# Softmax attention with four float32r terms per head, head pairs in the two halves of the array, and the V product issued for two key tiles at a time

## The edit

Queries and keys are split into two float32r parts, so a head's contraction has 4 x 8 rows and one or two shift rows. The heads of a pair lie in partitions 0 to 33 and 64 to 97, and their matmuls alternate. One slot of maxima is now 512 keys of both heads of a pair. The V product of two key tiles is issued together at every second key tile, between the third and the fourth score, from a ring of 12 blocks of probabilities in place of 8. V is laid out once for all heads, with 9 columns each, so that no copy per unit is left. The loads into the float32r tile and the shift are issued by GpSimd, in pieces of eight rows for queries. All loops are unrolled.

```diff
-TERMS = 9
+TERMS = 4
 KROWS = TERMS * HD
+KMAX = KROWS + 1
 KFULL = KROWS + 2
+Q_LOADS = 2 * TERMS + 1
+K_LOADS = 4
+HALF = P // 2
+VC = HD + 1
-RING = 8
+RING = 12
-        arena = sb("arena", [P, 16384])
+        with nc.sbuf_tensor("arena", [P, 16384], F32) as arena:
+            pass
+        qk_rows = sb("qk_rows", [P, 16384], F32R)
...
         def max_matmuls(pe, s, u, slot):
...
+            pair, tile, block = slot // (TC * NC), slot // NC % TC, slot % NC
...
+            if slot >= 2 or u > 0:
+                pe.wait_ge(s["max_read"], u * SLOTS + (slot - 1))
...
+            for r in range(2):
+                j = 2 * pair + r
+                at_q = q_cols(u, j) + tile * P
+                at_k = k_cols(u, j) + block * BANK
+                mm = nc.tensor.matmul(bank(3 + 2 * (slot % 2) + r), QS[rows_of(j, KMAX), at_q:at_q + P],
+                                      KS[rows_of(j, KMAX), at_k:at_k + BANK], start=True, stop=True)
+            mm.then_inc(s["max_raw"], 1)
...
-                nc.tensor.matmul(bank(i % 3),
-                                 cols(KS, KFULL, j * 2 * N + kt * P, k_at(n), P),
-                                 cols(QS, KFULL, j * BANK, q_at(n), BANK), start=True,
+                nc.tensor.matmul(bank(i % 3), KS[rows_of(j, KFULL), at_k:at_k + P],
+                                 QS[rows_of(j, KFULL), at_q:at_q + BANK], start=True,
                                  stop=True).then_inc(s["score_ready"], 1)
...
-                    mm = nc.tensor.matmul(bank(7)[32 * j:32 * j + 32, :], vcur[:, parity, kt, j, :],
+                    mm = nc.tensor.matmul(bank(7)[32 * j:32 * j + VC, :], vcur[:, kt, n // NC * GH + j, :],
...
+                    def values_before():
+                        if kt % 2 == 0:
+                            for back in (2, 1):
+                                if kt >= back:
+                                    values(n, kt - back)
+                                elif n > 0:
+                                    values(n - 1, KEY_TILES + kt - back)
+
+                    scores(n, kt, 0)
+                    scores(n, kt, 1)
+                    if fill:
+                        maxima_at(fill[0])
+                    if turn:
+                        values_before()
+                    scores(n, kt, 2)
+                    if not turn:
+                        values_before()
+                    scores(n, kt, 3)
+                    if turn:
+                        turn_on_tensor(pe, s, n + 1, next_maxima)
+                    for at in fill[1:]:
+                        maxima_at(at)
...
-                nc.vector.tensor_reduce(halves[:, slot:slot + 1], bank(3 + 2 * (slot % 2), 2), AX.X,
+                nc.vector.tensor_reduce(halves[:, 2 * slot:2 * slot + 2],
+                                        bank(3 + 2 * (slot % 2), 2).rearrange("p (r n) -> p r n", r=2), AX.X,
                                         ALU.max).then_inc(s["max_read"], 1)
...
         def softmax_gpsimd(pool, s):
+            def load_keys(g, done):
+                for r in range(2):
+                    for half in range(2):
...
+                        nc.gpsimd.dma_start(KS[first:first + 2 * HD, (g % 2) * 2 * N:(g % 2 + 1) * 2 * N]
+                                     .rearrange("p (a n) -> p a n", a=2),
+                                     rows[:, 2 * g:2 * (g + 1), :]).then_inc(done, 16)
+            def load_queries(u, done):
...
+                for r in range(2):
+                    for i in range(TERMS):
...
+                        nc.gpsimd.dma_start(to[first:first + HD, :].rearrange("p (a n) -> p a n", a=2),
+                                     rows[:, 2 * g:2 * (g + 1), c * BANK:(c + 1) * BANK]).then_inc(done, 16)
+                nc.gpsimd.dma_start(to[KROWS:KROWS + HALF + 1:HALF, :], zero_rows[:, :]).then_inc(done, 16)
...
+            load_queries(0, s["first_in"])
+            pool.wait_ge(s["k_out"], 16 * 2 * 2)
+            load_keys(0, s["first_in"])
+            pool.wait_ge(s["q_out"], 16 * 2)
+            for u in range(1, NC):
+                load_queries(u, s["chunks_in"])
+            load_keys(1, s["group_in1"])
+            for u in range(NC, 2 * NC):
+                load_queries(u, s["group_in1"])
             wait_normed(pool, s, T)
...
+            for u in range(UNITS):
+                put_shift(u)
+                if u >= NC and u % NC == 0 and u // NC < GROUPS - 1:
+                    g = u // NC + 1
+                    pool.wait_ge(s["score_ready"], u * STEPS)
+                    load_keys(g, s[f"group_in{g}"])
+                    for v in range(g * NC, (g + 1) * NC):
+                        load_queries(v, s[f"group_in{g}"])
```

More of the change, by code:

```diff
@@ L6 @@
 F32 = mybir.dt.float32
+F32R = mybir.dt.float32r
 BF16 = mybir.dt.bfloat16
@@ L881, in top1_sync @@
                              y_dram[c * BANK:(c + 1) * BANK, :].rearrange("(t p) d -> p t d", p=P)).then_inc(y_in[c], 16)
[L884 to L891, removed]
+        QS = qk_rows[:, 0:4 * N]
+        KS = qk_rows[:, 4 * N:8 * N]
+        PARTS = [osb[:, i * 2 * N:(i + 1) * 2 * N].rearrange("p (a n) -> p a n", a=2) for i in range(2)]
+        vcur = VCUR[:, :].rearrange("p (t h c) -> p t h c", t=KEY_TILES, h=H)
+        halves = sb("halves", [P, 2 * SLOTS])
         minus_max = sb("minus_max", [P, GH * TC])
-        shift_parts = sb("shift_parts", [GH * TC, 2 * P], BF16)
+        shift_parts = sb("shift_parts", [GH * TC, 2 * P])
         warm_exp = sb("warm_exp", [P, E])
@@ L897, in macaron, with part_of, q_cols, k_cols @@
         recips = sb("recips", [P, 2 * GH * TC])
[L900 to L908, removed]
-        def bias_of(n):
[L911 to L927, removed]
+        Q_SIDE, K_SIDE = 0, 1
+        BLOCKS = [(Q_SIDE, 0)] + [(K_SIDE, c) for c in range(NC)] + [(Q_SIDE, c) for c in range(1, NC)]
+        def part_of(n, part):
+            side, c = BLOCKS[n]
+            return PARTS[side][:, part, c * BANK:(c + 1) * BANK]
+        def bias_of(n):
+            side = BLOCKS[n][0]
+            return QKV_BIAS[:, side:side + 1]
+        def q_cols(u, j):
+            return (2 * (u % (2 * NC)) + j // 2) * BANK
+        def k_cols(u, j):
+            return (2 * (u // NC % 2) + j // 2) * N
+        def rows_of(j, rows):
+            return slice(HALF * (j % 2), HALF * (j % 2) + rows)
         def turn_on_tensor(pe, s, u, more):
@@ L934, in turn_on_tensor @@
             nc.tensor.transpose(bank(3)[0:GH * TC, 0:P], minus_max[:, :], ident[:, :]).then_inc(s["max_turned"], 1)
[L938 to L944, removed]
-        def max_matmuls(pe, s, u, slot):
[L948 to L967, removed]
@@ new lines, in max_matmuls @@
+        def max_matmuls(pe, s, u, slot):
+            pair, tile, block = slot // (TC * NC), slot // NC % TC, slot % NC
+            if slot == 0 and u == 0:
+                pe.wait_ge(s["first_in"], 16 * (K_LOADS + Q_LOADS))
+                pe.wait_ge(s["ones_in"], 16 * 2)
+            if slot == 0 and u == 1:
+                pe.wait_ge(s["chunks_in"], 16 * Q_LOADS * (NC - 1))
+            if slot == 0 and u >= NC and u % NC == 0:
+                pe.wait_ge(s[f"group_in{u // NC}"], 16 * (K_LOADS + Q_LOADS * NC))
+            if slot >= 2 or u > 0:
+                pe.wait_ge(s["max_read"], u * SLOTS + (slot - 1))
+            if slot == (0 if u == 1 else 2) and u > 0:
+                pe.wait_ge(s["shift_split"], u)
+            for r in range(2):
[5 more added lines that the diff above has]
+            mm.then_inc(s["max_raw"], 1)
@@ L1017, in softmax_tensor @@
             pe.wait_ge(w_softmax, 16 * 8)
[L1018 to L1026, removed]
+            for n, (side, c) in enumerate(BLOCKS):
+                pe.wait_ge(xt_ready, s["k"] * NC + c + 1)
+                if n >= 2:
+                    pe.wait_ge(s["low_part"], n - 1)
+                nc.tensor.matmul(bank(4 + n % 2), WQKV1[:, side * D:(side + 1) * D],
+                                 XT[:, c * BANK:(c + 1) * BANK], start=True, stop=True).then_inc(s["proj_raw"], 1)
             for c in range(NC):
@@ L1040, in scores @@
                     pe.wait_ge(s["shift_in"], (n + 1) * 32)
-                    if not (isinstance(n, int) and n == 0):
+                    if n > 0:
                         pe.wait_ge(s["exp_done"], n * STEPS)
@@ L1061, in values, with unit @@
                 mm.then_inc(s["pv_done"], 1)
-            def unit(n, parity, maxima, next_maxima):
-                late = AHEAD - FIRST_AHEAD if isinstance(n, int) and n == 0 else 0
+            def unit(n, maxima, next_maxima):
+                late = AHEAD - FIRST_AHEAD if n == 0 else 0
                 catch_up = (SLOTS - AHEAD) // 2
@@ L1073, in unit @@
                     slot = slots_before(kt)
[L1074 to L1079, removed]
-                    turn = maxima and slot == SLOTS
-                    values_after = 1 if turn else GH - 1 if maxima else GH - 2
@@ L1083, in unit @@
[L1083 to L1093, removed]
```

(152 more changed lines are left out.)

130 lines of the change are left out of this document (25 added, 105 removed).

## The program it belongs to

```python
def _L1_attn_ref(x, Wq, bq, Wk, bk, Wv, bv, Wo, bo):
    b, s, _ = x.shape
    q = jnp.einsum('bsd,ed->bse', x, Wq) + bq
    k = jnp.einsum('bsd,ed->bse', x, Wk) + bk
    v = jnp.einsum('bsd,ed->bse', x, Wv) + bv
    q = q.reshape(b, s, 16, 8).transpose(0, 2, 1, 3)
    ...
    scores = jnp.einsum('bhqd,bhkd->bhqk', q, k) / math.sqrt(8)
    attn = jax.nn.softmax(scores, axis=-1)
    out = jnp.einsum('bhqk,bhkd->bhqd', attn, v)
    out = out.transpose(0, 2, 1, 3).reshape(b, s, 128)
    return jnp.einsum('bsd,ed->bse', out, Wo) + bo
```

## The kernel as it stood

| what | value |
|---|---|
| time, median of 3 | 1215.63 us (1214.89 to 1217.86) |
| span of the profiled execution | 1218.1 us |
| TensorE matmul busy | 1051.6 us (86%) |
| VectorE busy | 841.5 us (69%) |
| ScalarE busy | 715.4 us (59%) |
| GpSimd busy | 166.9 us (14%) |
| mean granted TensorE clock | 0.903 of full speed |
| chain that ended last: TensorE | 80% |
| of it the V product, the scores, the maxima | 21%, 21%, 18% |

### Profiler output for the unedited kernel

The page is one execution under the profiler, slowest core; times in us unless marked ns, Lnnn a source line. Parts: engine busy times, 40 slices in busy tenths (PEclk is TensorE's granted clock), DMA queues, the critical chain, the costliest instruction groups (busy, mean ns, idle before and its releaser), DMA issues.

```text
span 1218.1 us, 21131 instructions
## 1 busy us (share of the span) xinstructions
PE 1051.6 (86%) x5729; PEld 421.7 (35%) x5730; DVE 841.5 (69%) x1293; ACT 715.4 (59%) x1442; POOL 166.9 (14%) x219
## 2 busy tenths in 40 slices
PE   8784935956899999998999999899999999997294
PEld 4373424932122222222222222222222222244194
DVE  5766642656978888887688888488888888424163
ACT  3542622742066777776677777477777777883172
POOL 2605634422000000000000000000000000000543
PEclk8896967976589999999899999799999999997597
DMA  9500002224100000010000000100000000000123
GB/s 241 74 1 1 0 31 55 61 64 131 38 34 34 8 1 1 1 38 27 16 1 1 1 7 35 41 1 1 1 1 1 1 1 1 1 1 18 51 66 93
DMA packets 41225, 35.97 MB, mean 30 GB/s; under 512 B 6080, under 2 KB 36416, under 8 KB 41152
## 3 DMA queue, kind: packets, MB, share of 16 engines
q1 hardware_dynamic: 38592, 29.65, 9.0%
q0 software_dynamic: 2560, 5.26, 1.3%
HBM read 22.14 MB, written 12.62 MB: 29 GB/s over the span
## 4 chain that ended last, share of the span: by engine, by line
PE 80%; DVE 10%; issue 3%; POOL 3%; DMA 2%; ACT 1%; SPq 0%; DVEq 0%; ACTq 0%; POOLq 0%
PE psum L1058 21%; PE psum L1045 21%; PE psum L961 18%; PE psum L339 5%; PE psum L680 4%; PE psum L691 4%; DVE halves L1142 3%; POOL sorted_in L851 2%; PE psum L264 2%; PE psum L291 2%; PE psum L277 1%; DVE stats L217 1%; DVE small L232 1%; DVE X L396 1%; DMA XT<-y_rows 1%
## 5 line engine op out<-in xcount | busy, mean ns | idle before, releaser
L1142 DVE TENSOR_REDUCE halves<-psum 128x1 f32<-128x1024 f32 x512 | 604.2, 1219 | 143.8 <-PE psum L961 143.5
L1239 ACT ACTIVATE probs<-psum 128x512 f32<-128x512 f32 x1024 | 535.4, 602 | 262.3 <-PE psum L1045 261.7
L961 PE MATMUL psum<-arena 72*128 (+1 forms) x1024 | 405.6, 405 | 20.3 <-DVE shift_parts L1157 6.7
L1045 PE MATMUL psum<-arena 74*128 (+1 forms) x1024 | 392.4, 389 | 10.1 <-issue 8.1
L1058 PE MATMUL psum<-probs,VCUR 128*32 128x512 f32 x2048 | 278.0, 615 | 0.2 <-ACT osb L1229 0.2
L1045 PEld LDWEIGHTS psum<-arena 74*128 (+1 forms) x1024 | 99.9, 98 | 346.3 <-issue 227.7
L961 PEld LDWEIGHTS psum<-arena 72*128 (+1 forms) x1024 | 99.2, 100 | 132.6 <-DVE halves L1142 41.8
L1293 POOL COPY VCUR<-XN x14 | 8.6, 613 | 718.9 <-PE psum L1058 718.9
L264 PE MATMUL psum<-ones 128*128 128x512 bf16 x69 | 28.5, 589 | 85.0 <-DMA sorted_in<-arena,dest 48.6
L1058 PEld LDWEIGHTS psum<-probs,VCUR 128*32 128x32 f32 x2048 | 40.6, 108 | 107.7 <-ACT probs L1239 95.7
L832 ACT ACTIVATE probs<-probs 128x512 f32<-128x512 f32 x48 | 30.2, 629 | 62.1 <-DVE probs L775 61.9
(11 more groups left out here) (160 smaller groups left out, 619.0 us busy)
## 6 DMA issues: line engine op xcount, KB each, us to landing
arena<-k_parts SPq DMA_DIRECT2D x48, 96.0 KB
arena<-q_parts SPq DMA_DIRECT2D x64, 72.0 KB
sorted_in<-osb SPq DMA_DIRECT2D x2, 1548.0 KB, 17.1
arena<-sorted_in SPq DMA_DIRECT2D x48, 64.5 KB, 1.9
W<-w SPq DMA_DIRECT2D x1, 2048.0 KB, 8.9
XT<-y_rows SPq DMA_DIRECT2D x8, 256.0 KB, 3.6
k_parts<-osb SPq DMA_DIRECT2D x4, 384.0 KB, 3.0
q_parts<-osb SPq DMA_DIRECT2D x12, 128.0 KB, 3.3
```

Of the source, the lines that this page charges most:

```text
L961: mm = nc.tensor.matmul(bank(3 + 2 * (slot % 2) + part), cols(QS, KROWS, head * BANK + tile * P, q_at(u), P), cols(KS, KROWS, head * 2 * N ...
L1045: nc.tensor.matmul(bank(i % 3), cols(KS, KFULL, j * 2 * N + kt * P, k_at(n), P), cols(QS, KFULL, j * BANK, q_at(n), BANK), start=True, sto ...
L1142: nc.vector.tensor_reduce(halves[:, slot:slot + 1], bank(3 + 2 * (slot % 2), 2), AX.X, ALU.max).then_inc(s["max_read"], 1)
L1239: nc.scalar.activation(probs[:, slot * BANK:(slot + 1) * BANK], bank(i % 3), ACT.Exp, scale=SCALE).then_inc(s["exp_done"], 1)
```

## On the chip

Run time went up by 17.9%.

The changed kernel takes 1433.9 us (median, 1432.25 to 1438.35) against 1216.0 us before: a ratio of 1.179 (95% interval 1.175 to 1.183), 218 us slower. The profiled execution took 1436.5 us.

A forecast was written before the change was run, and what follows sets the result against it. TensorE was taken to bound the attention before the change and VectorE after it, with some starving. 1216 - 38 (attention) - 3 (projection) + 12 (late start) gave about 1187 us; predicted 1185 us, range 1120 to 1245.

The forecast's parts named there:

- The step that failed: TensorE in the attention: full-clock durations used for both kernels, 2.86 us a key tile before and 1.9 us after.
- That float32r streams as fast as bfloat16, and that the halves overlap: Attention's maxima and scores: with both holding, eight matmuls cost about 0.9 us, and TensorE needs 1.9 us a key tile.
- That VectorE would starve behind the doubled V product: Attention: V product blocks TensorE 2.0 us, VectorE starves about 0.7 us; 5.4 us per key-tile pair, about 38 us less.
- That GpSimd's queue of loads would hold up the first shift: Start of attention: first shift queued behind 67 loads, 64 us at 0.96 us each, only 38 us of them hidden.
- that the start would lose time: Start of attention: some 10 us lost if an issue is cheaper, 25 us if not; 12 us taken.
- the shorter projection: Projection: one part fewer may save 3 us.
- The way named as the strongest to a slower time: Attention: float32r at half rate or no overlap, TensorE stays 45 us a unit, about 1240 us; chance of slower 0.25.

## Looking back

### Why the prediction was wrong

The prediction was about 1185 us (faster than the 1216 us of before), and it came out at 1434 us. Its range ended at 1245 us.

**The step that failed** is one that the prediction took without a word: it used durations at full clock for both kernels. It counted how long each matmul streams at 2.4 GHz and never asked whether TensorE would keep that clock. The main cause of the 218 us is that the two-part split leaves a contraction of 34 rows in place of 74, and under such matmuls the clock is granted at 0.64 to 0.70 from 500 to 1200 us, against 1.00 before in stretches of the attention without loads and 0.90 to 0.91 in those with them. A matmul then takes up to twice its time: a record of the V product lasts 1028 ns (800 to 900 us) in place of 605. Raising the contraction to 64 rows per half with rows that add nothing brought the changed kernel from 1433.9 to 1208.7 us and the clock back to 0.98 or more, with TensorE's instructions as they were. Cutting the kernel before to 34 rows took its clock to 0.50 and its time to 1806.1 us, in one run; of the change it had TensorE's unrolled loop besides, and nothing more. (It leaves out products of parts and the shift, so the numbers it works on differ too; the run with 64 rows has no such doubt.) It is not gaps: with the V product issued for one key tile at a time in place of two, TensorE was busy for 99% of the time and the clock was 0.50 throughout. It is not the 9 columns of V either: with 32 columns the time was 1435.5 us.

The Trainium skill's page "TensorE: Matmul & The Clock Gate", Part 1, says that the gate follows how busy the engine has lately been, and that the clock stays up if no idle gaps come between bursts. By that rule, TensorE should have been at full clock in two of these runs, the one with the V product at every key tile and the kernel before with 34 rows, for neither leaves it idle. The traces show 0.50 at 99% and 100% busy, and 1.00 at 99% busy in the kernel before. So the measurement decides: the busy share of the profile does not tell the clock.

**That float32r streams as fast as bfloat16, and that the halves overlap**, was right. The prediction said that the eight matmuls of a key tile would take 0.9 us, 0.11 us apart. With 64 rows at full clock a matmul record is 0.39 us long, as the bfloat16 one was, and two of maxima together take 0.50 us. Where nothing holds them up, two start together and the next two 0.23 us later (from 643.06 to 643.29 us), in the time that one bfloat16 matmul took before (0.22 us). Right behind a block of V products the second two start 0.33 us after the first two. The weight load of this type takes 0.185 us where the bfloat16 one took 0.098 us, and still fits under the 0.23.

**That VectorE would starve behind the doubled V product** (that of two key tiles, issued together) was right, and its size decided what the overlap is worth. The prediction had 0.7 us of starving and 5.4 us for two key tiles, and from that 38 us less. With 64 rows, at full clock, VectorE idles 1.05 us and ScalarE 1.64 us, and two key tiles take 5.67 us (V products start at 640.89 and 646.56 us), where the kernel before took 5.7. The 0.27 us between 5.4 and 5.67 make 2.2 us a unit of 16 key tiles, or about 32 of the 38 us. So even with the clock kept, the overlap wins next to nothing here: a unit takes 46.1 to 46.3 us from exp to exp against 46.5 before. What the 64-row kernel gains in the attention, 14.7 us (its exps span 751.3 us in place of 766.0), comes from the five units during which rows are loaded: together they take 25 us less than before, where the clock of the kernel before had fallen to between 0.90 and 0.95. The last unit takes 8 us more (49.1 us in place of 40.7).

**That GpSimd's queue of loads would hold up the first shift** was wrong; that the start would lose time was right, by less. The prediction took 12 us for it, from the 0.96 us of an indirect DMA, and 3 us off for the shorter projection, 9 us in sum. The direct DMAs of the change start 0.55 us apart, eight of them in 4.4 to 4.7 us, and GpSimd had issued all loads of the first two groups by 309.4 us, before the first shift was ready at 317.7 us. From the first projection matmul to the first exp the changed kernel took 71.4 us in place of 67.8, so 3.6 us more. The loss is ahead of the first maxima, which started 28.3 us behind the first projection matmul in place of 22.1 and waited for the DMA of the keys. The projection itself took 10.2 us in place of 11.0.

**A term that the prediction left out** is the part ahead of the attention, 15.6 us shorter. It lost two fills of GpSimd, 17 us together; that they are the cause was not tested.

**The way named as the strongest to a slower time** (float32r at half rate, or no overlap) was not what happened, and its 1240 us fell short by 194 us. A lower clock stands among none of the prediction's ways to be wrong.

### What to carry to other kernels

Before you shorten a contraction or pack small matmuls, look at the granted clock of a stretch that already runs that shape, and price the change at both levels: matmuls that use few rows may cost twice their full-clock time, and so do all others that stand among them. If the contraction must be short, padding it with rows that add nothing costs no matmul time (0.39 us a record at full clock with 34 rows and with 64) and was worth 225 us here, the time to fill the rows included. Measured were 34 rows, 34 or 64 rows in each of two halves, and 72 with 74 rows; where between them the clock is lost was not. And a share of busy time near 100% with fewer instructions per microsecond than before means a slower clock, not more work.

### What the runs showed of the hardware

- Bfloat16 matmuls of 34 rows, issued without a gap, with V products of 128 rows taking 37% of the time, kept TensorE at 1.2 GHz (0.50 in each stretch from 600 to 900 us); the same kernel with 72 and 74 rows ran at 1.00 where it had no loads.
- Pairs of 64-row matmuls in the two halves, the added rows zeros on the query side, ran at 0.98 to 1.00. Zeros as data did not lower the clock.
- With 33 and 34 rows in the halves, the clock came up about at the end of a V block of 3.6 us and was gone again before or when the next one started, 3.7 to 4.8 us later. With V blocks of 1.9 us it never came up between 350 and 1300 us.
- Float32r matmuls of 64x512 in the two halves started two at a time, 0.23 us apart at full clock; a bfloat16 one over the whole array started every 0.22 us.
- Issuing 1024 matmuls more left a kernel no slower: 1423.9 us in one run, against 1432.3 to 1438.4 in four.
